# Two attentions in one kernel: the second one's score operands on 128-row tiles, one head a tile, each row loaded twice

**Profile.** The page is one execution under the profiler, slowest core; times in us unless marked ns, Lnnn a source line. Parts: engine busy times, 40 slices in busy tenths (PEclk is TensorE's granted clock), DMA queues, the critical chain, the costliest instruction groups (busy, mean ns, idle before and its releaser), DMA issues. The chain is left out here.

```text
span 2725.5 us, 44399 instructions
## 1 busy us (share of the span) xinstructions
PE 2106.4 (77%) x13288; PEld 1265.2 (46%) x13289; DVE 1583.9 (58%) x4585; ACT 1048.0 (38%) x2498; POOL 335.1 (12%) x425
## 2 busy tenths in 40 slices
PE   5888399999998655539999999997601999999900
PEld 3444155555554444314444444434501778787800
DVE  3888387888873333357666666633633444444469
ACT  0111046666666111106555555552122333333300
POOL 0000101111111000011111111110075000000072
PEclk8999679999999877758666666667755999999955
DMA  3666845555550466553343232303276111111172
GB/s 115 177 186 182 183 107 129 130 125 120 118 118 13 125 158 162 153 94 95 85 104 87 74 69 52 58 10 102 85 249 208 39 38 38 38 38 38 33 233 79
DMA packets 337239, 289.41 MB, mean 106 GB/s; under 512 B 192160, under 2 KB 286368, under 8 KB 335568
## 3 DMA queue, kind: packets, MB, share of 16 engines
q1 hardware_dynamic: 327120, 256.63, 36.9%
q0 software_dynamic: 8064, 26.42, 2.8%
q10 hardware_dynamic: 1920, 4.72, 0.9%
HBM read 166.88 MB, written 119.54 MB: 105 GB/s over the span
## 5 line engine op out<-in xcount | busy, mean ns | idle before, releaser
L1716 ACT ACTIVATE a_p<-a_st 128x512 f32<-128x512 f32 (+3 forms) x1536 | 675.4, 493 | 520.0 <-PE a_st L1757 506.6
L1757 PE MATMUL a_st<-a_q,a_k 98*128 98x512 f32 (+7 forms) x1536 | 584.0, 447 | 22.1 <-ACT a_p L1716 8.8
L1733 PE MATMUL a_r<-a_k,a_q 48*128 48x512 f32 (+7 forms) x1536 | 482.8, 448 | 132.8 <-DMA a_k<-k_high 92.3
L1645 DVE CUSTOM_DVE_ANT_0 a_kept<-a_r,mask 128x128 f32<-128x128 f32 (+3 forms) x1024 | 455.9, 486 | 186.3 <-PE a_r L1733 181.5
L1757 PEld LDWEIGHTS a_st<-a_q,a_k 98*128 98x128 f32 (+1 forms) x1536 | 310.6, 223 | 318.1 <-ACT a_p L1716 186.6
L1774 PE MATMUL a_o<-a_p,a_v 128*32 128x512 f32 (+3 forms) x3072 | 396.7, 596 | 0.0
L1648 DVE TENSOR_REDUCE a_mx<-a_r 128x1 f32<-128x512 f32 x512 | 329.4, 685 | 104.3 <-PE a_r L1733 102.2
L1733 PEld LDWEIGHTS a_r<-a_k,a_q 96*128 96x128 f32 (+1 forms) x1536 | 282.0, 229 | 222.2 <-DMA a_k<-k_high 93.1
L1627 POOL TENSOR_SCALAR_AFFINE_SELECT a_p<-a_p 128x512 f32<-128x512 f32 x256 | 163.0, 637 | 1067.0 <-ACT a_p L1716 1067.0
L1159 PE MATMUL ex_h<-ex_xh,w_high 128*128 128x128 f16 x1152 | 247.4, 226 | 0.1
L1159 PE MATMUL ex_h<-ex_xl,w_high 128*128 128x128 bf16 x1152 | 240.4, 220 | 0.0
(11 more groups left out here) (182 smaller groups left out, 2419.6 us busy)
## 6 DMA issues: line engine op xcount, KB each, us to landing
a_v<-v_rows SPq DMA_DIRECT2D x128, 128.0 KB, 4.6
sw<-w_dram SPq DMA_DIRECT2D x16, 1024.0 KB, 5.5
a_q<-q_high SPq DMA_DIRECT2D x120, 128.0 KB, 3.8
a_k<-k_high SPq DMA_DIRECT2D x120, 128.0 KB, 4.2
sorted_rows<-a_zeros POOLq DMA_DIRECT2D x8, 1152.0 KB, 5.5
ex_xc<-sorted_rows SPq DMA_DIRECT2D x72, 128.0 KB, 2.0
expert_rows<-ex_yc SPq DMA_DIRECT2D x72, 128.0 KB, 1.7
q_high<-lp_out SPq DMA_DIRECT2D x32, 256.0 KB
```

The lines of the kernel that those rows point to most:

```text
L1645: nc.vector.tensor_tensor_reduce(kept[:, n % BANKS, 0:width], scores, mask[:, 512 - width:512], 1.0, 3 * MASKED, ALU.add, ALU.max, best).t ...
L1716: nc.scalar.activation(prob[:, h, u % KEPT, 0:width], ps_st[s % 3][:, 0:width], ACT.Exp, scale=scale).then_inc(p_ready, 1)
L1733: return nc.tensor.matmul(ps[e][:, 0:width], part_of(0, g, h, 0, depth)[:, qt * P:(qt + 1) * P], part_of(1, g, h, 0, depth)[:, k0 * P:k0 * ...
L1757: nc.tensor.matmul(ps_st[s % 3][:, 0:width], part_of(1, g, h, 0, depth + 2)[:, j * P:(j + 1) * P], part_of(0, g, h, 0, depth + 2)[:, q0:q0 ...
```

**Starting point.**

| what | value |
|---|---|
| time, median of 3 runs | 2734.96 us (2726.13 to 2742.04) |
| time of the profiled execution | 2727.19 us, its span 2725.5 us |
| mean granted TensorE clock | 0.802 |
| TensorE matmuls busy (PE) | 2106.4 us, 77% of the span |
| VectorE busy (DVE) | 1583.9 us, 58% |
| ScalarE busy (ACT) | 1048.0 us, 38% |

**Task.**

```python
# first attention (L = 32): q_for_k and k_lat are (4, 16, 1024, 32)
att = jnp.einsum('bhql,bhkl->bhqk', q_for_k, k_lat) * L ** (-0.5)
att = softmax(where(causal, att, -inf));  y_lat = jnp.einsum('bhqk,bhkl->bhql', att, v_lat)

# second attention (hd = 16): q, k, v are (4, 16, 1024, 16)
scores = jnp.einsum('bhqd,bhkd->bhqk', q, k) / jnp.sqrt(jnp.float32(hd))
attn = softmax(where(causal, scores, finfo.min));  o = jnp.einsum('bhqk,bhkd->bhqd', attn, v)
h = layernorm(x + o @ w_o)
# then the experts: gelu(h @ w1 + bb1) @ w2 + bb2, weighted and summed, and a layernorm
```

**Patch.** For the second attention, `attention` is still given 16 rows a part, but each part now takes 32 rows of the tile: the load reads a source in which every row is repeated (`copies` = 2, row by row), so that each of the 16 rows of q and of k lies on two neighbouring partitions. A score is then contracted over 96 rows and comes out twice as large; the exponential's scale is divided by 2. A tile holds one head, so the second attention has 12 tiles for q and 12 for k, where it had 6 and 6. The first attention has `copies` = 1, and its instructions stay as they were. The branch of `row_scores` for two heads a tile is dropped: each of a pair's two matmuls waits for its own bank.

```diff
@@ -1514,20 +1514,19 @@
     return piece, maxima, output
 
 
-def attention(nc, t, name, cst, mask, qk, vs, part_rows, scale, os, xs=None):
+def attention(nc, t, name, cst, mask, qk, vs, rows, scale, os, xs=None):
 
 
     FILLS = 8
     if xs is not None:
         zeros = t.sbuf(f"{name}_zeros", [P, TILES * C // FILLS])
         blank, filled = t.sem(f"{name}_blank"), t.sem(f"{name}_filled")
-    together = P // (4 * part_rows)
-    tiles = GROUP // together
-    depth = 3 * part_rows
+    copies = L // rows
+    depth = 3 * L
     ps_r = [t.psum(f"{name}_r{n}", [P, 512]) for n in range(BANKS)]
     ps_st = [t.psum(f"{name}_st{n}", [P, 512]) for n in range(3)]
     ps_o = t.psum(f"{name}_o", [P, 512])
-    stack = [[t.sbuf(f"{name}_{w}{n}", [P, T], F32R) for n in range(SETS * tiles)] for w in "qk"]
+    stack = [[t.sbuf(f"{name}_{w}{n}", [P, T], F32R) for n in range(SETS * GROUP)] for w in "qk"]
     ones = t.sbuf(f"{name}_ones", [2, T], F32R)
     vh = t.sbuf(f"{name}_v", [P, SETS, GROUP, KB, 2 * HD])
     prob = t.sbuf(f"{name}_p", [P, GROUP, KEPT, 512])
@@ -1552,12 +1551,8 @@
     LOADS = 16 * 6 * 2
     event_of_piece, event_of_maxima, event_of_output = number_events()
 
-    def place_of(g, h):
-        return g % SETS * tiles + h // together, P // together * (h % together)
-
     def part_of(w, g, h, first, rows):
-        n, base = place_of(g, h)
-        return stack[w][n][base + first:base + first + rows]
+        return stack[w][g % SETS * GROUP + h][first:first + rows]
 
     def masked_before(g, u):
         return len(DIAGONAL) * g + len([d for d in DIAGONAL if d <= u])
@@ -1566,8 +1561,10 @@
         for h in range(2 * pair, 2 * pair + 2):
             for part, parts in enumerate(((0, 0), (0, 1), (1, 0))):
                 for w, hl in enumerate(parts):
-                    eng.dma_start(part_of(w, g, h, part * part_rows, part_rows).bitcast(F32),
-                                  qk[w][hl][GROUP * g + h, 0:part_rows, :]).then_inc(loaded[g % SETS][pair], 16)
+                    src = qk[w][hl][GROUP * g + h, 0:rows, :]
+                    if copies > 1:
+                        src = src.unsqueeze(1).to_broadcast([rows, copies, T])
+                    eng.dma_start(part_of(w, g, h, part * L, L).bitcast(F32), src).then_inc(loaded[g % SETS][pair], 16)
 
     with nc.Block() as block:
         @block.sync
@@ -1713,7 +1710,7 @@
                     if h == 0 and UNITS * g + u >= KEPT:
                         act.wait_ge(pv_done, UNITS * g + u - KEPT + 1)
                     width = column_width(u)
-                    nc.scalar.activation(prob[:, h, u % KEPT, 0:width], ps_st[s % 3][:, 0:width], ACT.Exp, scale=scale).then_inc(p_ready, 1)
+                    nc.scalar.activation(prob[:, h, u % KEPT, 0:width], ps_st[s % 3][:, 0:width], ACT.Exp, scale=scale / copies).then_inc(p_ready, 1)
                     if s in TAKE_AFTER and g >= TAKE_AFTER[s]:
                         take_output(g - TAKE_AFTER[s], TAKE_AFTER[s])
             take_output(GROUPS - 1, 1)
@@ -1733,16 +1730,10 @@
                     return nc.tensor.matmul(ps[e][:, 0:width], part_of(0, g, h, 0, depth)[:, qt * P:(qt + 1) * P],
                                             part_of(1, g, h, 0, depth)[:, k0 * P:k0 * P + width], start=True, stop=True)
 
-                if together == 1:
-                    for e in range(2):
-                        if n + e >= BANKS:
-                            pe.wait_ge(r_free, n + e + 1 - BANKS)
-                        scores(e).then_inc(r_ready, 1)
-                else:
-                    if n >= BANKS:
-                        pe.wait_ge(r_free, n + 2 - BANKS)
-                    for e in range(2):
-                        scores(e).then_inc(r_ready, 1)
+                for e in range(2):
+                    if n + e >= BANKS:
+                        pe.wait_ge(r_free, n + e + 1 - BANKS)
+                    scores(e).then_inc(r_ready, 1)
 
             def column_scores(g, s):
                 u, h = divmod(s, GROUP)
```

**Outcome.** Change in run time: -4.7%.

| | before | after |
|---|---|---|
| median time | 2738.5 us (4 runs, 2726.13 to 2749.4) | 2607.86 us (4 runs, 2604.01 to 2613.45) |
| span of the profiled execution | 2725.5 us | 2602.2 us |
| mean granted TensorE clock | 0.802 | 0.874 |
| second attention, first to last column score | 631.1 us | 508.1 us |

The ratio is 0.9526, with a 95% interval of 0.948 to 0.9572: the changed kernel is 4.7% faster.

The account below looks back on a forecast made before the run. The prediction took the second attention as bound by TensorE at a low clock. It summed 2735 us - 122 us (gain) + 8 us (loads) = 2621 us, and predicted 2622 us, range 2600 to 2660 us.

Parts of the forecast that it names:

- The step from shape to clock: Second attention: at 96 contracted rows instead of 48, its clock of 0.65 would become the first attention's 1.00.
- The gain: Second attention, first to last column score: would last the first attention's 509.3 us instead of 631.1, 121.8 us less.
- The added loads: Start of the second attention: longer first loads from twice the bytes, plus the zero fill, would add an estimated 8 us.
- The way to the other side: Second attention: low clock stays, two heads' overlap is lost, 10 us of loads; about 2775 us; slower given 0.04.

**Why the prediction was right.**

**The main cause.** The second attention was bound by TensorE at a low granted clock, and the depth of its score matmuls (the number of rows that one matmul contracts over) set that clock. With 96 contracted rows instead of 48 the clock of the stage went from 0.65 to 1.00, and the stage from 631.1 to 508.1 us between its first and last column score; the whole kernel went from 2738.5 to 2607.86 us, 0.9526 of its time. The number of matmuls and their columns did not change, and no work went away: half of the contracted rows only repeat what the others hold. With zeros in their place the stage did the same (clock 1.00, 509.1 us).

**The step from shape to clock.** The prediction inferred from two stages of one trace, 96 rows at 1.00 and 48 rows at 0.65, that the clock comes with the depth. That was a comparison of two stages with other things different too. The runs make it a cause: one head a tile with 48 rows gave that stage a clock of 0.76 and the kernel 2741.54 us against 2741.61 us before, so the new placement alone is worth nothing; making the first attention 48 rows deep took its clock from 1.00 to 0.75 and its column scores from 509.0 to 640.7 us, while the second attention kept 1.00 and 508.8 us.

**What a busy TensorE tells.** In the second attention before, TensorE was busy for 535.61 of 568 us. A page that shows a busy engine looks like one with nothing to gain short of less work, but there the same 512-column row-score matmul took 606 ns on average against 409 ns in the first attention. With one head a tile and 48 rows, 24 us with 23.81 busy at 2.4 GHz were followed by 24 us with 24.00 busy at 1.2 GHz, with 147 matmuls in the first and 95 in the second. Busy time as the profile counts it does not tell the two levels apart: 572.62 of 576 us busy went with a clock of 0.76 at 48 rows, 430.79 of 438 us with 1.00 at 96. The profile models the ends of matmuls, so its busy time says that the engine had matmuls in hand and not how fast it ran. The Trainium skill, in "TensorE: Matmul & The Clock Gate", Part 1, says that a gate holds the engine's clock at a half or a full rate, by how busy the engine has been lately. The two rates agree with the windows here, which stand at 0.50 or 1.00 or mix the two; on busy time, as the profile counts it, the measurement decides.

**The gain.** The prediction took the first attention's time between its column scores as the second's: 121.8 us less. Measured: 1727.4 - 1219.3 = 508.1 against 631.1 us, 123.0 us less.

**The added loads.** The prediction put an estimated 8 us on the start of the stage, for twice the bytes and the zero fill beside them. This term was too large. The first row score came 1.4 us later (1186.1 against 1184.7 us), of which 0.6 us were there in the first attention already (334.2 against 333.6 us), and the first column score came 1.0 us earlier. In the steady part the doubled bytes cost nothing that can be seen: the column scores span 508.1 us at 130 GB/s with the repeated rows and 509.1 us at 87 GB/s with zeros.

**The total.** 2622 us were predicted, 2607.86 measured. Two sizes of the sum were too high, both in the same direction: the 8 us for the loads, and a start that did not match the gain. The 121.8 us were read from the profiled execution, which took 2727.19 us, but were taken off the median, 2734.96 us, 7.8 us more. Taken off the profiled time they give 2605.4 us; the profiled execution of the changed kernel took 2604.01 us. From median to median the change saved 130.6 us, more than the 123.3 us between the two profiled spans. The kernel before was slower in the runs with the lower mean clock (2721.91 us at 0.808, 2757.31 us at 0.793), which fits a larger gain in its slower runs, but no trace of a slower run was taken.

**The way to the other side.** The prediction feared that the clock would stay low and the overlap of the two heads be lost, at about 2775 us. The kernel with one head a tile and 48 rows is near that case, and half of it came true: the row scores of 512 columns occupied 84% of their summed durations instead of 69%. But the mean clock of the stage rose at the same time from 0.65 to 0.76, and the kernel took 2741.54 us against 2741.61. The 2775 us had the low clock stay as it was, and 10 us of loads that this kernel does not have; they lie 33 us above what it took. Two heads in separate row halves were the worse choice here: with them, or with one head a tile at 48 rows, the kernel took 2742 us, with one head a tile at 96 rows 2607.86. The Trainium skill, in "TensorEngine Tiling (Array Packing)", section Key Properties, says that different tiles of the array can run their matmuls in parallel. The trace before agrees, with 187.9 us of row-score matmuls in 129.4 us (69%), where one head a tile had 151.0 us in 126.4 us (84%).

**What stays open.** Why the placement alone moves the mean clock from 0.65 to 0.76 was not isolated. The short waits of TensorE that the placement removed (2.98 us busy of 4 ahead of one fall) are the likely reason, but that is argued, not shown. Only two depths were run, 48 and 96 rows (50 and 98 for the column scores). Where between them the clock changes is open, and so is whether the number of rows counts as such or that 48 rows fit into one row half of the array, as each head did before (rows 0 to 47 or 64 to 111), and 96 reach into both. The waits of each matmul of a pair for its own bank were not run by themselves; with them, one head a tile and 48 rows the total was the same as before.

**What to carry to other kernels.**

Where TensorE is the bound, read the granted clock of the stage beside its busy share: at 0.65 with a full engine there is time to win without removing any work. If the matmuls of such a stage contract over few rows, repeat the rows or add rows of zeros on both operands and look at the clock again; here a 48-row and a 96-row matmul took 404 and 410 ns at the full clock, so the extra rows were free on the engine. Choose the filling by what it costs at the start of the stage and in SBUF: repeating the rows in the loads made the first row score 1.4 us later, writing the zeros at the start of the stage 34.0 us.

**What the runs showed of the hardware beyond that.**

- Rows of zeros serve the clock as well as rows with data: 1.00 with half of the 96 rows at zero.
- The kernels with a stage of swinging clock were also the less steady ones. The kernel before ranged from 2721.91 to 2757.31 us over 13 runs, with mean clocks from 0.808 down to 0.792, the shortest run at the highest clock; with one head a tile and 48 rows the range was 2727.71 to 2754.24 us over 10 runs. The changed kernel stayed within 2604.01 to 2613.45 us over 4 runs, at 0.871 to 0.874, and the one with rows of zeros within 2636.19 to 2641.18 us over 4.
- Half the clock did not double the recorded duration of a matmul: 404 against 625 ns for the row scores of 512 columns with 48 rows, in two neighbouring stretches of 24 us of one trace. The 147 and 95 matmuls of those stretches are not the same mix of widths, so their ratio is no price of the clock.
- In the changed kernel neither short waits (3.31 us busy of 4) nor full DMA engines (a share of 1.00) brought the clock of the second attention down from 1.00.
